# The opening of a macaron transformer block on one core: first scalings moved up, later transposes and biases reordered

## The diff under test

Five things, all in the opening:

- VectorE scales the first two `x_norm2` tiles ahead of the aggregation and the variances of the other six tiles, not behind them.
- TensorE leaves out the second block of four warming products.
- TensorE makes the transposes of sequence 0's other `x_norm2` tiles behind `hidden(0, 0)`, not ahead of it, and the transposes of sequence 0's `x_norm` ahead of `rest_dense(0)`.
- ScalarE evaluates `hidden(0, (0, 1))` ahead of `rest_affine(0)` and `hidden(0, (2, 3))` ahead of `rest_affine(1)`.
- ScalarE, and no longer VectorE, adds the `attn_b` bias of the second sequence of the pair; it has a semaphore of its own.

```diff
--- before.py
+++ after.py
@@ -224,6 +224,7 @@
         first_nT_ready = sem("first_nT_ready")
         first_x0T_full = sem("first_x0T_full")
         first_x0T_ready = sem("first_x0T_ready")
+        second_x0T_ready = sem("second_x0T_ready")
         first_attn_full = sem("first_attn_full")
         attn_full = sem("attn_full")
         xattn_ready = sem("xattn_ready")
@@ -572,10 +573,13 @@
                     act.wait_ge(first_x0T_full, 1)
                     act.activation(first_pair(x0T), pair_view(X0_BANK[0]), ACT.Identity,
                                    bias=consts[:, C_ATTNB:C_ATTNB + 1]).then_inc(first_x0T_ready, 1)
+                    hidden(0, (0, 1))
                     rest_affine(0)
-                    hidden(0, (0, 1))
+                    hidden(0, (2, 3))
                     rest_affine(1)
-                    hidden(0, (2, 3))
+                    act.wait_ge(x0T_full, 2)
+                    act.activation(x0T[:, PAIRS_OF_SEQUENCES[0][1], REST], REST_X0_BANK[1][:, REST], ACT.Identity,
+                                   bias=consts[:, C_ATTNB:C_ATTNB + 1]).then_inc(second_x0T_ready, 1)
                     output(0)
 
                 def rest_affine(j):
@@ -745,13 +749,16 @@
                 dve.tensor_scalar(tile(out, b, t), tile(x_res, b, t), mean_var[:, n, t, 0:1],
                                   st_rstd[:, n, at + t:at + t + 1], ALU.subtract, ALU.mult).then_inc(done, 1)
 
-            def first_stats(tiles, so_far):
+            def first_stats(tiles):
 
                 for n in range(2):
-                    if so_far:
+                    if tiles[0] > 0:
                         dve.wait_ge(x_in[2 * n], 16)
                     for t in tiles:
                         dve.bn_stats(stats[:, n, t, :], tile(x_res, 2 * n, t)).then_inc(stats_done, 1)
+
+            def first_variances(tiles, so_far):
+
                 dve.wait_ge(stats_done, so_far + 2 * len(tiles))
                 for n in range(2):
                     for t in tiles:
@@ -767,11 +774,13 @@
 
                 rest = range(1, TB)
                 dve.wait_ge(x_first_in, 16)
-                first_stats(range(1), 0)
-                first_stats(rest, 2)
+                first_stats(range(1))
+                first_variances(range(1), 0)
+                first_stats(rest)
                 dve.wait_ge(rstd_ready, 1)
                 for n in range(2):
                     scale_tile(x_norm2, n, 2 * n, 0, TB, normed_twice)
+                first_variances(rest, 2)
                 for n in range(2):
                     scale_tile(x_norm, n, 2 * n, 0, 0, normed_once)
                 dve.wait_ge(rstd_ready, 2)
@@ -787,12 +796,12 @@
                     for t in rest:
                         scale_tile(x_norm, n, 2 * n, t, 0, normed_once)
                 dve.wait_ge(consts_ready, 1)
+                dve.wait_ge(x0T_full, 1)
+                dve.tensor_scalar(x0T[:, 0, REST], REST_X0_BANK[0][:, REST], consts[:, C_ATTNB:C_ATTNB + 1],
+                                  None, ALU.add).then_inc(x0T_ready, 1)
                 for j, b in enumerate(PAIRS_OF_SEQUENCES[0]):
-                    dve.wait_ge(x0T_full, j + 1)
-                    dve.tensor_scalar(x0T[:, b, REST], REST_X0_BANK[j][:, REST], consts[:, C_ATTNB:C_ATTNB + 1],
-                                      None, ALU.add).then_inc(x0T_ready, 1)
                     dve.wait_ge(attn_full, j + 1)
-                    dve.wait_ge(x0T_ready, j + 1)
+                    dve.wait_ge((x0T_ready, second_x0T_ready)[j], 1)
                     dve.tensor_tensor(x0T[:, b, REST], REST_N_BANK[j][:, REST], x0T[:, b, REST], ALU.add
                                       ).then_inc(xattn_ready, 1)
 
@@ -808,7 +817,7 @@
 
             def x0T_done(f, k, j):
 
-                return 4 * f + 2 * k + j + 1
+                return 4 * f + 2 * k + j
 
             def front_add(f, k):
 
@@ -1109,12 +1118,12 @@
                 pe.wait_ge(wattn_in, 16)
                 pe.wait_ge(first_nT_ready, 1)
                 pe.matmul(pair_view(N_BANK[0]), wattn[:], first_pair(xT), start=True, stop=True).then_inc(first_attn_full, 1)
-                rest_transposes(x_norm2, REST_N_BANK[0], 0, normed_twice, 2).then_inc(nT_full, 1)
                 pe.wait_ge(xattn_ready, 2)
                 hidden(0, 0)
+                rest_transposes(x_norm2, REST_N_BANK[0], 0, normed_twice, 2).then_inc(nT_full, 1)
                 rest_transposes(x_norm2, REST_N_BANK[1], 2, normed_twice, TB + 1).then_inc(nT_full, 1)
+                rest_transposes(x_norm, REST_X0_BANK[0], 0, normed_once, 2).then_inc(x0T_full, 1)
                 rest_dense(0)
-                rest_transposes(x_norm, REST_X0_BANK[0], 0, normed_once, 2).then_inc(x0T_full, 1)
                 rest_transposes(x_norm, REST_X0_BANK[1], 2, normed_once, TB + 1).then_inc(x0T_full, 1)
                 rest_dense(1)
                 output(0, 0)
@@ -1433,7 +1442,6 @@
             warm(8)
             pe.wait_ge(rows_in, 16 * 9)
             pe.transpose(banks[7][:, 0:NCONST], const_rows[:], ident[0:NCONST, 0:NCONST]).then_inc(consts_T, 1)
-            warm(4)
             pe.wait_ge(consts_ready, 1)
             ffn_from_experts(0)
             pe.wait_ge(o_biased, E - 1)
```

## What the kernel has to compute

```python
def ffn(x):                        # called with layernorm(x)
    x_attn = (layernorm(x) * ln_g + ln_b) @ attn_w + attn_b + x
    g = x_attn.reshape(2, 8, 128, 128)          # 2 micro-batches, 8 experts
    h = gelu(einsum('metd,edf->metf', g, w1) + b1)
    y = einsum('metf,efd->metd', h, w2) + b2
    return gelu(y @ next_w + next_b)

x = x + 0.5 * ffn(layernorm(x))
x = x + attention(layernorm(x))    # q, k, v projections, causal softmax, output projection
x = x + 0.5 * ffn(layernorm(x))
```

## Baseline

| | before |
|---|---|
| time, median of 3 runs | 408.14 us (407.9 to 408.49) |
| the profiled execution, its own time | 407.47 us |
| its span in the trace | 405.7 us |
| TensorE (PE) busy | 396.0 us, 98% |
| VectorE (DVE) busy | 303.2 us, 75% |
| ScalarE (ACT) busy | 295.7 us, 73% |
| GpSimd (POOL) busy | 265.2 us, 65% |
| TensorE's share of the chain that ended last | 83% |

### One profiled run, no edit

The page is one execution under the profiler, slowest core; times in us unless marked ns, Lnnn a source line. Parts: engine busy times, 40 slices in busy tenths (PEclk is TensorE's granted clock), DMA queues, the critical chain, the costliest instruction groups (busy, mean ns, idle before and its releaser), DMA issues.

```text
span 405.7 us, 8306 instructions
## 1 busy us (share of the span) xinstructions
PE 396.0 (98%) x2831; PEld 305.2 (75%) x2831; DVE 303.2 (75%) x1027; ACT 295.7 (73%) x827; POOL 265.2 (65%) x352
## 2 busy tenths in 40 slices
PE   6999989999999999999999999999999999999997
PEld 6889877777777877667777777777777776679886
DVE  5879588989988479998784887888749998553332
ACT  3555799887788577888883889888758879833564
POOL 5365169998999848989874889888835866511000
PEclk9999999999999999999999999999999999999999
DMA  7992000000000000000000000000052000001521
GB/s 203 267 259 78 2 1 2 2 1 2 2 0 2 0 2 2 2 1 2 1 2 2 0 2 1 2 2 0 3 139 71 2 0 2 2 0 42 147 74 52
DMA packets 23171, 13.93 MB, mean 34 GB/s; under 512 B 7069, under 2 KB 20954, under 8 KB 23130
## 3 DMA queue, kind: packets, MB, share of 16 engines
q1 hardware_dynamic: 22976, 13.34, 12.4%
q10 hardware_dynamic: 154, 0.07, 0.1%
HBM read 12.35 MB, written 1.05 MB: 33 GB/s over the span
## 4 chain that ended last, share of the span: by engine, by line
PE 83%; DVE 7%; POOL 4%; ACT 3%; SPq 1%; DMA 1%; issue 0%; DVEq 0%; ACTq 0%
PE bank L1322 15%; PE bank L1306 14%; PE bank L1293 14%; PE bank L1150 7%; PE bank L1161 6%; PE bank L1063 6%; PE bank L1064 4%; PE bank L1065 4%; PE bank L1340 4%; DVE prob L945 2%; ACT prob L650 2%; POOL prob L463 2%; PE bank L1331 2%; PE bank L1177 2%; PE bank L1136 1%; PE bank L1083 1%
## 5 line engine op out<-in xcount | busy, mean ns | idle before, releaser
L463 POOL TENSOR_TENSOR prob<-prob,row_rec 128x384 f32<-128x384 f32 (+3 forms) x256 | 176.2, 721 | 58.6 <-DVE row_rec L952 58.4
L650 ACT ACTIVATE prob<-prob,neg_max 128x128 f32<-128x128 f32 (+3 forms) x256 | 140.2, 549 | 30.0 <-DVE neg_max L945 30.0
L945 DVE CUSTOM_DVE_ANT_0 prob<-bank,mask 128x128 f32<-128x128 f32 (+3 forms) x256 | 109.4, 483 | 26.4 <-PE bank L1293 25.7
L1306 PE MATMUL bank<-ident,prob 128*128 128x128 f32 x640 | 85.8, 273 | 1.3 <-ACT probT L660 0.7
L1306 PEld LDWEIGHTS bank<-ident,prob 128*128 128x128 f32 x640 | 74.9, 141 | 14.4 <-ACT probT L660 1.5
L1322 PE MATMUL bank<-probT,v_sb 128*64 128x256 f32 (+3 forms) x512 | 76.0, 439 | 0.0
L961 DVE COPY probT<-bank 128x512 f32<-128x512 f32 (+1 forms) x96 | 56.2, 596 | 23.1 <-PE bank L1306 20.9
L1322 PEld LDWEIGHTS bank<-probT,v_sb 128*64 128x64 f32 x512 | 33.9, 136 | 42.8 <-issue 38.2
L660 ACT COPY probT<-bank 128x512 f32<-128x512 f32 (+1 forms) x96 | 48.3, 510 | 13.6 <-PE bank L1306 11.5
L650 ACT ACTIVATION_READ_ACCUMULATOR prob<-prob,neg_max 128x1 f32 x256 | 47.8, 187 | 0.0
L1293 PE MATMUL bank<-k_hi,q_lo 64*128 64x128 f32 (+3 forms) x256 | 44.8, 345 | 1.0 <-DVE q_lo L875 1.0
(11 more groups left out here) (123 smaller groups left out, 643.4 us busy)
## 6 DMA issues: line engine op xcount, KB each, us to landing
w_sb<-in_L_ffn_w SPq DMA_DIRECT2D x32, 256.0 KB, 5.3
out_x<-x_res SPq DMA_DIRECT2D x7, 128.0 KB, 1.9
x_res<-in_L_attn_resid_stream SPq DMA_DIRECT2D x2, 256.0 KB, 5.1
probT<-in_L_attn_W_q SPq DMA_DIRECT2D x1, 512.0 KB, 6.9
probT<-in_L_attn_W_k SPq DMA_DIRECT2D x1, 512.0 KB, 8.8
probT<-in_L_attn_W_v SPq DMA_DIRECT2D x1, 512.0 KB, 7.7
wo<-in_L_attn_W_o SPq DMA_DIRECT2D x1, 512.0 KB, 7.1
bv_row<-in_L_attn_b_v SPq DMA_DIRECT2D x1, 512.0 KB, 8.0
```

What stands on the lines that cost most here:

```text
L463: pool.tensor_tensor(chunk, chunk, row_rec[:, p % 2, s:s + 1].broadcast_to([P, P * (qi + 1)]), ALU.mult).then_inc(prob_ready, 1)
L650: act.activation(chunk, chunk, ACT.Exp, bias=neg_max[:, p % 2, s:s + 1], scale=-1.0, accum_out=row_sum[:, p % 2, s:s + 1]).then_inc(exp_do ...
L945: dve.tensor_tensor_reduce(prob[:, p % 2, h, Q_AT[qi]:Q_AT[qi] + w], src, mask[:, S - w:S], -SCALE, BIG, ALU.add, ALU.min, neg_max[:, p % ...
L1306: ins = pe.transpose(bank[:, at + (qi - key) * P:at + (qi - key + 1) * P], prob[:, p % 2, h, Q_AT[qi] + key * P:Q_AT[qi] + (key + 1) * P], ...
```

## A guess before measuring

The prediction took gapless TensorE work from the hidden start on as the bound: hidden start unmoved, output 0.85 us later behind it, handed on to the end. 408.14 + 0.85 = 409.0 us, range 408.0 to 411.0.

## Timing with the edit

The edit hardly moved the run time (+0.41%).

| | before | after |
|---|---|---|
| time, median | 407.97 us (14 runs, 407.18 to 409.58) | 409.88 us (14 runs, 407.98 to 410.86) |
| ratio, 95% interval | | 1.0041 (1.0028 to 1.0054), slower |
| the profiled execution: time, span | 407.47, 405.7 us | 409.93, 408.1 us |

One thing is needed to read the median: four of the 14 runs after took 407.98 to 408.05 us, and the other ten 409.41 to 410.86 us; the profiled one is of the ten. The ratio and its interval come from all runs; they are not the quotient of the medians.

The account below looks back on a forecast made before the run.

Parts of the forecast that it names:

- The start of the hidden products does not move: Opening: the VectorE add that releases expert 0's hidden products comes no earlier, so they start near 9.45 us.
- ScalarE's place between the hidden and the output products costs 0.85 us: Behind the hidden start: dense products wait for ScalarE, output starts near 5.1 in place of 4.27 us, 0.85 more.
- That is the sum, and a lower clock is only the upper end of the range: Whole kernel: 408.14 + 0.85 = 409.0 us; a lower TensorE clock only sets the upper end, 411.0.
- The clock term: Expert 0's hidden products: should TensorE's clock drop with less work ahead, their 1.99 us grow by up to 2 us.
- Slower: Whole kernel: the changed kernel takes longer than before, chance 0.54; same 0.35, faster 0.11.

## Afterwards

### Why the prediction was right in the time and wrong in the main cause

The forecast was 409.0 us, 408.0 to 411.0, slower the likeliest. Measured were 409.88 us, in the range, and 1.0041 times before (407.97 us; interval 1.0028 to 1.0054), slower.

The main cause of the slowdown is TensorE's clock. Without the second block of four warming products, expert 0's hidden products ran at the lower level and took 3.68 us in place of 1.99 (granted clock 0.50 from 10 to 12.5 us, after TensorE had stood idle for 1.1 us). With the block put back, and all else as changed, they took 1.99 us and the kernel 408.56 us; with the block taken from the kernel before, and nothing else changed, they took 3.72 us and the kernel 409.11 us. The kernel before took 408.03 us beside these. In ratios, the missing block alone gave 1.0026 (1.0008 to 1.0044) and the rest of the change, with the block kept, 1.0011 (1.0002 to 1.002).

- "The start of the hidden products does not move": right in the trace after, in part by luck. The prediction said that the two scalings moved up push GpSimd's second power later, and with it the three scalings that stand ahead of the add; it put the start at 9.45 us, and it was 9.44. About 0.2 us of that push came from data that arrived later in this execution. In the kernel after with four warming products in TensorE's idle time, which has the same list on VectorE, the start was 9.22, so the add did come 0.25 us earlier there. The scalings moved up alone gave 1.0005 times before (0.9995 to 1.0014), but in their trace TensorE's warming products held the start back to 10.08.
- "ScalarE's place between the hidden and the output products costs 0.85 us": right in kind, near in size. The output products started 5.28 us behind the hidden start at the high clock, in place of 4.27: 1.01 us. The estimate was short by 0.16, mainly because the second dense product stands alone on the chain with 0.91 us and was counted with 0.65, its time between other products. On the other side 0.24 us came back, which the prediction did not have: the next hidden products load their weights without the 0.40 us of idle time that they had before. The net cost of the order is 0.77 us.
- "That is the sum, and a lower clock is only the upper end of the range": this step failed. The clock term, up to 2 us, was sized well (1.69 us in the trace), but it was left out of the likeliest case. The trace has it, and ten of 14 runs took 409.41 us or more. The sum with it is 0.77 + 1.69 - 0.03 = 2.4 us, the growth of the span from 405.7 to 408.1 us. That the forecast of 409.0 us came near the median is therefore partly luck: no run lay between 408.05 and 409.41 us, and the four without the loss took what the kernel before took. "Slower" came true through the term that was set aside.
- What hid the order's cost in the other four runs, which took about 408.0 us like the median of before: the profile before, from which the 4.27 us and the start at 9.47 were taken, is of one of its faster executions (407.47 us). Where the clock rises later, the warming block itself is slow (its eight passes took 1.09 us in that profile, 1.54 in the kernel after with the block put back, 1.69 in the kernel before with the scalings alone moved) and holds up the first transposes; the hidden products then start at 9.92 and 10.08 us, not 9.47. In the kernel after the start was 9.44 without the block and 9.22 with it in the idle time, which would offset most of the 0.77. That this happens in the middle executions of before is argued from those traces, not seen in one of its own, and none of the four runs has a trace either.

The warming products thus cost about half a microsecond where the clock rises late (hidden start 9.92 us with the block put back, 9.44 without) and save 1.7 us behind them. The Trainium skill, "TensorE: Matmul & The Clock Gate", section "What's actually happening", says that "the default state is throttled, and activity releases the throttle". The traces agree: the first 16 passes of every kernel took 3.51 to 3.78 us, 219 ns a pass or more, and later ones 110 ns. The same section says that the point of the rise varies by ±500 ns. Here it varied by far more: by the durations it fell within the first block (before), between it and the first transposes (after), within the second block (with the block put back), or behind the hidden products (before without the block), which by an estimate from these durations is from about 5 to 14 us.

What stays open: why four warming products in TensorE's idle time, 0.89 us right ahead of the hidden ones, kept the time at 408.0 to 408.28 us in seven runs of ten (the other three took 409.46 to 409.88), and the block at its old place kept all ten at 408.99 or less. The runs show the difference and not its reason. Nor do the ten longer runs of the kernel after seem to be one case. Six have a mean granted clock of 0.991 or 0.996, which points to a fall as in the profiled one (0.996); four, of 410.53 to 410.86 us, have 1.00, as had the traced run of 410.17 us in which the clock had not risen. That these four are such runs is likely and not shown.

### What to carry to other kernels

Products that compute nothing are part of the critical path's pace if they stand ahead of the first real work: before taking them out, ask what TensorE does between there and its first long stretch, and put the lower clock into the likeliest case when the gap grows. An earlier instruction on an in-order engine helps only if the next thing that the path waits for does not slip behind it; here the scalings gained 0.6 us and the add 0 to 0.25. And compare the time of the profiled execution with the median before building a sum on it: a kernel whose clock rises at a different moment in each execution has no single opening.

### What the runs showed of the hardware

- The granted clock in the rows can read 1.00 while products take twice their time: with the warming block taken from the kernel before, 3.72 us of hidden products stand under 1.00 (1.99 us at the high level), as do the first 16 passes of every kernel, which took 3.51 us or more where 16 at 110 ns would be 1.8. It seems that the column holds 1.00 until the first change that is recorded, so a low clock from the start is told by durations alone.
- One build ran at either level from one execution to the next: the kernel after took 407.98 to 408.05 us or 409.41 to 410.86 us, and the kernel before without its warming block 407.24 to 410.17 us, with nothing changed between the runs.
